# Expert tiles: small ones first, conversion inside the own tile, gathers paced by TensorE and set between the scatters

## What was changed

The schedule puts the smaller tiles of an expert first. Blocks 1 and 2 of a tile's gate/up weights and its down weights are converted at the start of the tile itself, block 0 and the chunks of x between the row evictions of the tile before. All eight transposes stand together. TensorE raises a count 21 times in a tile's gate/up; the first six gathers wait for six values of it, ten gathers stand between and behind the four scatters. SyncE loads gate ahead of the table rows and up behind them, reads all its registers at a tile's start and no longer waits for the down weights at its end.

```diff
-            do(dve.tensor_reduce(pairs[:, :], spared[:, :, 1:LESS:2], AX.X, ALU.add))
-            do(dve.tensor_tensor(whole[:, :], tiles[:, :], halves[:, :], ALU.subtract))
-            do(dve.tensor_tensor(mark0[:, 0, :], whole[:, :], pairs[:, :], ALU.add))
-            do(dve.tensor_tensor(mark0[:, 1, :], tiles[:, :], pairs[:, :], ALU.subtract))
-            do(dve.tensor_scalar(mark[:, :, :], mark0[:, :, :], 0.0, None, ALU.max))
+            do(dve.tensor_reduce(mark[:, 1, :], spared[:, :, 1:LESS:2], AX.X, ALU.add))
+            do(dve.tensor_tensor(mark[:, 0, :], halves[:, :], mark[:, 1, :], ALU.subtract))
...
-            do(dve.tensor_scalar(smaller[:, :, :], past[:, :, :], 0.0, None, ALU.is_ge))
-            do(dve.tensor_scalar(over[:, :, :], past[:, :, :], 0.0, None, ALU.max))
+            do(dve.tensor_tensor(smaller[:, :, :], index[:, :].unsqueeze(1).to_broadcast([P, 2, SCHED_COLS]),
+                                 tile_mark[:, :, :], ALU.is_lt))
+            do(dve.tensor_tensor(over[:, :, :], index[:, :].unsqueeze(1).to_broadcast([P, 2, SCHED_COLS]),
+                                 tile_mark[:, :, :], ALU.min))
...
-        ROWS_AFTER = (0, 2, 5)
+        PACES = MC * (DC - 1)
+        GATHERS_AT_PACE = (11, 13, 15, 17, 19, 21)
+        GATHERS_BETWEEN = ((0, 9), (9, 11), (11, 13), (13, 15))
...
             def tile(t):
-                load_entries(t)
-                load_gate_up(t - 1)
-                load_rows(t - 2)
-                load_down(t - 1)
-                hold(d_loaded, 16 * t)
+                entries, expert, rows = scheduled(t, FIRST_ROW, TABLE_PAD), expert_of(t - 1), rows_of(t - 2)
+                load_entries(t, entries)
+                load_gate_or_up(t - 1, 0, expert)
+                load_rows(t - 2, rows)
+                load_gate_or_up(t - 1, 1, expert)
+                load_down(t - 1, expert)
...
+                for m in runs:
+                    if m < len(GATHERS_AT_PACE):
+                        hold(gu_pace, PACES * (t - 2) + GATHERS_AT_PACE[m])
                     pool.indirect_dma_start(
...
             def tile(t):
-                gather(t)
-                scatter(t - 2)
+                for q in range(Q):
+                    gather(t, range(*GATHERS_BETWEEN[q]))
+                    scatter(t - 2, q)
+                gather(t, range(GATHERS_BETWEEN[Q - 1][1], RUNS))
...
+            def start_of(t):                      # ScalarE
+                for j in range(1, MC):
+                    gate_up_hi(t, j)
+                for k in range(MC):
+                    down_hi(t, k)
+                for j in range(MC):
+                    silu(t, j)
             def tile(t):
-                for k in range(MC):
-                    down_hi(t - 1, k)
-                silu(t - 1, 0)
-                silu(t - 1, 1)
-                gate_up_hi(t, 0)
-                gate_up_hi(t, 1)
-                silu(t - 1, 2)
-                left_rows(t - 1, 0)
-                gate_up_hi(t, 2)
-                for c in range(DC):
-                    x_hi(t, c)
-                    if c in ROWS_AFTER:
-                        left_rows(t - 1, 1 + ROWS_AFTER.index(c))
+                start_of(t - 1)
+                for q in range(Q):
+                    left_rows(t - 1, q)
+                    for c in (2 * q, 2 * q + 1):
+                        x_hi(t, c)
+                    if q == 1:
+                        gate_up_hi(t, 0)
...
+            def weights_of(t):                    # VectorE
+                for j in range(1, MC):
+                    gate_up_lo(t, j)
+                for k in range(MC):
+                    down_lo(t, k)
             def tile(t):
-                for k in range(MC):
-                    down_lo(t - 1, k)
+                weights_of(t - 1)
                 hidden(t - 1, 0)
-                for c in range(DC // 2):
+                for c in range(DC):
                     transpose_rows(t, c)
                     if c == 0:
                         rows_to_gather(t + 1)
                 hidden(t - 1, 1)
-                for c in range(DC // 2, DC):
-                    transpose_rows(t, c)
-                gate_up_lo(t, 0)
-                gate_up_lo(t, 1)
                 hidden(t - 1, 2)
-                right_rows(t - 1, 0)
-                gate_up_lo(t, 2)
-                for c in range(DC):
-                    x_lo(t, c)
-                    if c in ROWS_AFTER:
-                        right_rows(t - 1, 1 + ROWS_AFTER.index(c))
+                for q in range(Q):
+                    right_rows(t - 1, q)
+                    for c in (2 * q, 2 * q + 1):
+                        x_lo(t, c)
+                    if q == 1:
+                        gate_up_lo(t, 0)
...
+                        if c % 2 and (n, c) != (1, DC - 1):   # TensorE, gate/up
+                            last.then_inc(gu_pace, 1)
```

More of the change, by code:

```diff
@@ L977, in schedule_stage @@
         halves = sb(mem, "halves", [P, E], F32)
-        pairs = sb(mem, "pairs", [P, E], F32)
-        whole = sb(mem, "whole", [P, E], F32)
         mark = sb(mem, "mark", [P, 2, E], F32)
-        mark0 = sb(mem, "mark0", [P, 2, E], F32)
         index = sb(mem, "index", [P, SCHED_COLS], F32)
@@ L984, in schedule_stage @@
         tile_mark = sb(mem, "tile_mark", [P, 2, SCHED_COLS], F32)
-        past = sb(mem, "past", [P, 2, SCHED_COLS], F32)
         smaller = sb(mem, "smaller", [P, 2, SCHED_COLS], F32)
@@ L1062, in _ @@
                                  own_mark[:, :, :, :].rearrange("p a c e -> p (a c) e"), AX.X, ALU.add))
-            do(dve.tensor_tensor(past[:, :, :], index[:, :].unsqueeze(1).to_broadcast([P, 2, SCHED_COLS]),
-                                 tile_mark[:, :, :], ALU.subtract))
-            do(dve.tensor_scalar(smaller[:, :, :], past[:, :, :], 0.0, None, ALU.is_ge))
-            do(dve.tensor_scalar(over[:, :, :], past[:, :, :], 0.0, None, ALU.max))
+            do(dve.tensor_tensor(smaller[:, :, :], index[:, :].unsqueeze(1).to_broadcast([P, 2, SCHED_COLS]),
+                                 tile_mark[:, :, :], ALU.is_lt))
+            do(dve.tensor_tensor(over[:, :, :], index[:, :].unsqueeze(1).to_broadcast([P, 2, SCHED_COLS]),
+                                 tile_mark[:, :, :], ALU.min))
             do(dve.tensor_tensor(lost[:, :], over[:, 0, :], over[:, 1, :], ALU.add))
@@ L1144, in experts_stage @@
         D_BANK = (banks[6:8], banks[0:2], banks[2:4], banks[6:8])
-        ROWS_AFTER = (0, 2, 5)
+        PACES = MC * (DC - 1)
+        GATHERS_AT_PACE = (11, 13, 15, 17, 19, 21)
+        GATHERS_BETWEEN = ((0, 9), (9, 11), (11, 13), (13, 15))
+        assert PACES == 21
         gu_loaded, d_loaded, entry_loaded = sem("gu_loaded"), sem("d_loaded"), sem("entry_loaded")
@@ L1154, in experts_stage @@
         down_done, left_ready, right_ready = sem("down_done"), sem("left_ready"), sem("right_ready")
+        gu_pace = sem("gu_pace")
         fence = {n: sem(f"fence2_{n}") for n in ("pool", "sp")}
@@ L1177, in scheduled, with load_entries @@
                 return sp.value_load(sched_row[0:1, bass.ds(SCHED_WORDS * t + word, 1)], min_val=0, max_val=most)
-            def load_entries(t):
-                first_row = scheduled(t, FIRST_ROW, TABLE_PAD)
+            def load_entries(t, first_row):
                 wait(sp, rows_made, t)
@@ L1185, in load_entries, with rows_of, load_rows @@
                                  ).then_inc(entry_loaded, 16)
-            def load_rows(t):
-                first_row = scheduled(t, FIRST_ROW, TABLE_PAD)
+            def rows_of(t):
+                return (scheduled(t, FIRST_ROW, TABLE_PAD),
+                        [scheduled(t, TAIL_ROW + half, TABLE_PAD + SLOT_ROWS - HALF_QUARTER) for half in range(2)])
+            def load_rows(t, rows):
+                first_row, tail_rows = rows
                 wait(sp, scattered, 16 * Q * t)
@@ L1198, in load_rows @@
                 for half in range(2):
-                    tail_row = scheduled(t, TAIL_ROW + half, TABLE_PAD + SLOT_ROWS - HALF_QUARTER)
                     for m in range(2):
@@ L1202, in load_rows, with load_gate_or_up, load_down @@
                         sp.dma_start(entry_now[k * QUAD:(k + 1) * QUAD, Q - 1, :],
-                                     table[bass.ds(tail_row, HALF_QUARTER), :].rearrange("(r m) two -> m r two", m=2)[m, :, :]
+                                     table[bass.ds(tail_rows[half], HALF_QUARTER), :].rearrange("(r m) two -> m r two", m=2)[m, :, :]
                                      ).then_inc(entry_kept, 16)
             def expert_of(t):
-                e = sp.value_load(sched_row[0:1, bass.ds(SCHED_WORDS * t + EXPERT, 1)], min_val=0, max_val=E - 1)
+                e = scheduled(t, EXPERT, E - 1)
                 first = isinstance(t, int) and t == 0
-                only = {} if first else {"cond": sp.value_load(sched_row[0:1, bass.ds(SCHED_WORDS * t + CHANGED, 1)], min_val=0, max_val=1)}
```

(84 more changed lines are left out.)

## What the kernel has to compute

```python
x = x + attention(layernorm(x), ctx_512, ctx_512, Wc, bc)      # x (16, 512, 1024) float32
# then the part in which the change acts, on hidden = layernorm(x), 8192 rows
x2d = hidden.reshape(8192, 1024)
routing_weights, selected = top_k(softmax(x2d @ gate_kernel), 8)      # 32 experts
routing_weights = routing_weights / sum(routing_weights)
sorted_inputs = take(x2d, sort_idx // 8)                              # 65536 rows by expert
w0 = ragged_dot(sorted_inputs, gate_proj, group_sizes)                # (1024, 384) each
w1 = ragged_dot(sorted_inputs, up_proj, group_sizes)
expert_out = ragged_dot(silu(w0) * w1, down_proj, group_sizes)        # (384, 1024) each
output = sum over the 8 of a token (routing weight * its row of expert_out)
x = x + output
```

## Where the time went without the edit

| what | value |
|---|---|
| time, median of 3 runs | 9863.48 us (9860.83 to 9865.02) |
| profiled execution | 9859.24 us, span 9857.5 us |
| TensorE (PE) busy | 9198.7 us, 93% of the span |
| VectorE, ScalarE, GpSimd busy | 68%, 47%, 53% |
| PE busy in 3700:4700, 4700:5700, 5700:6700 us | 985.28, 994.60, 994.09 us |
| PE busy in 6700:7700, 7700:8700, 8700:9600 us | 982.89, 989.26, 896.74 us |
| granted TensorE clock in these six stretches | 1.00 |
| gu_raw loads, d_raw loads | 2 x 4 x 384 KB and 1536 KB for each tile that changes the expert |
| chain that ended last | PE 53%, issue 5%, DVE 4%, POOL 2%, DMA 2% |

### Its profile

How to read it: one execution, slowest core, us unless ns; L and a number is a source line. 1 busy time by engine, 2 the same in 40 slices (tenths; PEclk the granted TensorE clock), 3 DMA queues, 4 the chain that set the end, 5 groups by cost and what they waited for, 6 DMA issues and landing times.

```text
span 9857.5 us, 163648 instructions
## 1 busy us (share of the span) xinstructions
PE 9198.7 (93%) x44592; PEld 7674.0 (78%) x44593; DVE 6714.9 (68%) x11583; ACT 4621.7 (47%) x7714; POOL 5213.1 (53%) x5081
## 2 busy tenths in 40 slices
PE   7888888888887799999999999999999999999999
PEld 5666666666665688888888888888888888888888
DVE  7888888888887565666655566656666566656565
ACT  6677677667775233333333333333433333333333
POOL 2344344434443465666655566656666555655555
PEclk9999999999998899999999999999999999999999
DMA  2111111111110455555544555545555454654554
GB/s 76 36 38 36 36 36 40 36 36 36 42 36 27 102 123 110 111 117 125 125 107 107 111 129 113 112 105 123 125 115 113 105 113 107 131 114 110 110 119 95
DMA packets 582616, 884.13 MB, mean 90 GB/s; under 512 B 321809, under 2 KB 395537, under 8 KB 582034
## 3 DMA queue, kind: packets, MB, share of 16 engines
q0 software_dynamic: 209920, 604.72, 27.8%
q1 hardware_dynamic: 372242, 274.31, 10.9%
HBM read 1031.23 MB, written 375.92 MB: 143 GB/s over the span
## 4 chain that ended last, share of the span: by engine, by line
PE 53%; issue 5%; DVE 4%; POOL 2%; DMA 2%; ACT 1%; SPq 1%; POOLq 0%; DVEq 0%; ACTq 0%
PE bank L1473 35%; PE bank L1494 18%; POOL xg L1266 2%; DMA out_rows<-rows_out,entry_now 2%; DVE gu_lo L1390 1%; POOL out_rows L1278 1%; DVE xT L1379 1%; DVE h L1402 1%; DMA xg<-xn_rows,gather_row 0%; DVE xT_lo L1384 0%; DVE h_hi L1405 0%; DVE h_lo L1407 0%; DMA entry_now<-slot_table 0%; ACT gated L1323 0%; SPq L1194 0%
## 5 line engine op out<-in xcount | busy, mean ns | idle before, releaser
L1266 POOL DMA_INDIRECT xg<-xn_rows,gather_row x2304 | 2957.0, 1283 | 2460.7 <-DVE xT L1379 1796.9
L1473 PE MATMUL bank<-xT_hi,gu_hi 128*128 128x512 f32 (+2 forms) x6912 | 2560.6, 370 | 100.6 <-DVE xT_lo L1384 91.5
L1473 PE MATMUL bank<-xT_hi,gu_lo 128*128 128x512 f32 (+2 forms) x6912 | 2545.6, 368 | 2.6 <-issue 2.6
L1473 PE MATMUL bank<-xT_lo,gu_hi 128*128 128x512 f32 (+2 forms) x6912 | 2545.4, 368 | 0.0
L1323 ACT ACTIVATE gated<-bank 128x512 f32<-128x512 f32 x432 | 258.6, 599 | 3105.6 <-PE bank L1473 3105.6
L1473 PEld LDWEIGHTS bank<-xT_hi,gu_hi 128*128 128x128 f32 x6912 | 1299.6, 188 | 294.0 <-issue 78.3
L1473 PEld LDWEIGHTS bank<-xT_hi,gu_lo 128*128 128x128 f32 x6912 | 1299.9, 188 | 162.0 <-issue 3.0
L1473 PEld LDWEIGHTS bank<-xT_lo,gu_hi 128*128 128x128 f32 x6912 | 1300.3, 188 | 156.8
L1402 DVE TENSOR_TENSOR h<-bank,gated 128x512 f32<-128x512 f32 x432 | 297.6, 689 | 1555.3 <-ACT gated L1323 1555.3
L1494 PE MATMUL bank<-d_hi,h_hi 128*128 128x512 f32 x3162 | 1247.1, 394 | 52.4 <-DVE h_lo L1407 52.4
L1494 PE MATMUL bank<-d_hi,h_lo 128*128 128x512 f32 x3162 | 1236.6, 391 | 0.0
(11 more groups left out here) (161 smaller groups left out, 15270.3 us busy)
## 6 DMA issues: line engine op xcount, KB each, us to landing
gu_raw<-in_L_ffn_gate_proj SPq DMA_DIRECT2D x576, 384.0 KB
gu_raw<-in_L_ffn_up_proj SPq DMA_DIRECT2D x576, 384.0 KB
d_raw<-in_L_ffn_down_proj SPq DMA_DIRECT2D x144, 1536.0 KB
xg<-xn_rows,gather_row POOLq DMA_INDIRECT x2304
x_t<-in_x SPq DMA_DIRECT2D x64, 512.0 KB
out_rows<-x SPq DMA_DIRECT2D x64, 512.0 KB, 2.6
xn_rows<-xn SPq DMA_DIRECT2D x64, 512.0 KB
entry_in<-slot_table SPq DMA_DIRECT2D x580, 4.0 KB
```

Source lines behind the costliest of these rows:

```text
L1266: pool.indirect_dma_start(out=xg[:, m, :], out_offset=None, in_=quarter_rows, in_offset=bass.IndirectOffsetOnAxis(ap=gather_row[:, m:m + 1 ...
L1473: last = nc.tensor.matmul(bank[:, 0:cols], w[:, c, n, j * P:(j + 1) * P], v[:, c, 0:cols], start=(c == 0 and w is gu_hi and v is xT_hi), s ...
```

## A guess before measuring

The prediction took TensorE to bound the expert stage; 20 us won in small tiles, 5 us lost to block 0's conversion and 8 us won at expert changes gave 23 us won, 9840 us, range 9805 to 9890.

## On the chip

The edit cost 2.1% of the run time.

| kernel | time, median | beside its own runs of before |
|---|---|---|
| before | 9863.07 us (9857.41 to 9868.13, 8 runs) | |
| after | 10071.11 us (10048.12 to 10091.84, 8 runs) | ratio 1.021, 95% interval 1.0199 to 1.0221 |

The change makes the kernel 208 us slower. The profiled execution has a span of 10089.6 us against 9857.5 us, so the two traces differ by 232 us.

A forecast was written before the change was run, and what follows sets the result against it.

The forecast's parts named there:

- the sum for the forecast: Expert stage: 20 us won in small tiles, less 5, plus 8, makes 23 us won and 9840 us.
- TensorE is the bound and the change leaves its work alone: Expert stage, 3700 to 9600 us: TensorE busy 5843 of 5900 us at full clock; matmuls, columns, bytes and conversions unchanged.
- Won: 23 us in sum, by shorter waits for VectorE: TensorE's waits for VectorE: about 49 small tiles at 0.4 us give 20 us; 20 - 5 + 8 = 23 us won.
- Lost: 0.1 us in each small tile, 5 us: Small tiles: converting block 0 between row evictions just ahead of first use may stop TensorE 0.1 us each, 5 us.
- Won: 8 us at changes of the expert: Where an expert's weights change: longer waits, perhaps 8 us, become shorter, since a full tile now hides the load.
- The way to the other side: GpSimd's loop: Gathers, scatters, landing, transposes: 41 us against 38, 3 us in 20 to 25 tiles, about 9905 us; slower chance 0.18.
- The clock: TensorE in the expert stage: taken at full clock, with no term for time at a lower clock.

## Looking back

### Why the prediction was wrong

The main cause of the outcome is that the four row scatters stand between the sixteen gathers of a tile. With that alone put back the changed kernel took 9834.0 us instead of 10071.1; with that alone added to the kernel before, that one took 10162.5 us instead of 9862.2. The gathers of a tile then take 36.5 us to issue instead of 26.8, their last rows come when VectorE has already nothing else to do, and h, which stands behind the transposes, comes late for TensorE. There is one buffer for the gathered rows, so gather, landing, transposes and the next gather make a loop. A 384-row tile gives it 37.4 us of TensorE's work; in a run of such tiles it took 51.7 and 48.9 us. TensorE's stops grew by 176 us, and its matmuls, for 220 us instead of 29 at the lower clock, took 56 us more.

The step that failed: the sum for the forecast had no term for this loop. The loop stood beside it as a rival, at 41 us, with 9905 us as its price, which lay outside the stated range of 9805 to 9890 us.

Point by point:

- **TensorE is the bound and the change leaves its work alone.** Right, and it is why the loss could be counted: the time lost over the bare matmuls, in stops and at the lower clock, rose from 123 to 353 us, and that difference is the one of the spans.
- **Won: 23 us in sum, by shorter waits for VectorE.** For the whole change this is wrong. The rest of the change, without the interleaving, won 28.2 us (9834.0 against 9862.2), but that the totals are near is luck, as the terms were off: a 384-row tile was put at 0.6 us lost, 0.4 of it to be had in 49 tiles, from one tile that was the first of its run. In a run the second lost 2.6 and the third 4.3 us. With the change less its interleaving they lose 0.9 us each, which is worth 111 - 44 = 67 us, and about half of that is given back: 512-row tiles lose 0.33 instead of 0.05 us (21 us), and the second tile of the stage, now a small one, loses 15.7 us where it lost 1.9. The other 448-row tiles lose 0.3 us, not 0.5.
- **Lost: 0.1 us in each small tile, 5 us, by converting block 0 just ahead of its first use.** The wait came and was mis-sized. With the scatters behind the gathers TensorE waited for that conversion 48 times, 0.42 us each, 20 us together.
- **Won: 8 us at changes of the expert, as small tiles go first.** No run shows this term, and the traces speak against it. With the small tiles last again the changed kernel took 10074.4 us against 10071.1, within the spread of either. Before, the 512- and 448-row tiles lost some 12 us in all, so little was to be had outside the 384-row tiles; small tiles first cost the second tile of the stage 14.9 us where with them last it lost 2.1.
- **The way to the other side: GpSimd's loop, about 41 us against 38, 3 us in 20 to 25 tiles, 9905 us.** This is the mechanism that happened, held for unlikely (slower by over 0.2% had a chance of 0.18) and mis-sized. The 9905 us are 9840 plus 65, so they keep the 23 us that the text calls gone; without them it would have been 9930. The issue of sixteen gathers and four scatters was put at 33.4 us from mean durations of the kernel before. It measured 36.5 us on average and 41.6 us in the run of small tiles shown (6279.96 to 6321.55), as single instructions were held by VectorE for up to 10 us. Landing and resuming took 3.9 and 1.2 us, where the 41 us left some 2 for both with no row behind them, and the transposes 5.0 us, so the loop was 51.7 us. The second and third 384-row tiles of a run lost 8.3 and 11.2 us, not 3, and a late tile passed its delay on to the 448-row tile behind (5.1 us in seven of them).
- **What the mean could not show.** The gather's mean fell with the change, from 1283 to 1256 ns, while 31 of 2880 gathers and scatters grew to over 7 us. In that trace they do so only where five weight conversions of VectorE run without a gap, 8 us, and where a GpSimd instruction begins 0.5 or 0.6 us ahead of them, in 31 of 49 such cases; in the order of before the conversions stood in shorter groups apart from each other. With short pauses between them the changed kernel took 9945.2 us: so about 126 of the 237 us that the interleaving costs in the changed kernel go with the long holds. The other 111 us come without any long hold. That they come by the scatters' own issue (1.97 us each, and 0.3 us to the next instruction) and their waits for evicted rows is argued from the issue of 35.6 against 26.8 us; no run divides them. And without the interleaving the same conversions, with no pauses, fall on scatters, for which nobody waits: no GpSimd DMA instruction took over 3.72 us there, and the kernel was faster than before.
- **The clock.** Put at nothing. After a stop of TensorE the granted clock was 0.60 over 4 us, and 33 matmuls took 1.9 us longer than at full clock. Over the stage the same matmuls kept TensorE busy for 6333.8 us instead of 6277.9, so 56 of the 232 us between the two traces are time at the lower clock; with the scatters behind the gathers the busy time was 6276.9 us.

What stays open: how much of the 28 us won comes from the pacing, and how much from the conversion order; that was not run. Nor was the order of the tiles turned back without the interleaving, where its cost at the start of the stage might weigh. The old conversion order with the new loads took 10257.3 us, but there ScalarE waited 668.5 us for the up weights, so it says nothing on the conversions by themselves.

### What to carry to other kernels

Before work is put between the issues of a gather, write down the loop that the gather closes (issue, landing, the consumer, the buffer's release), with longest and not mean durations, and hold it against the shortest tile and not the mean one; a run of short tiles decides. Then ask what slack stands between the last landing and its consumer: here one scatter inside was free and four cost 237 us. An off-path engine's long unbroken stretch of instructions belongs beside the other engine's issue that nobody waits for.

### What the runs showed of the hardware

- A gather of usually 1.0 us on GpSimd lasted 9.3 us, and a scatter of usually 1.6 us 10.0 us, while VectorE ran tensor_tensor instructions from SBUF back to back, across the ends of several of them. All 31 began 0.5 or 0.6 us ahead of the first weight conversion; 18 others that began there took 1.6 to 2.2 us. Begun 0.1 us behind the first conversion's start, they took 3.1 to 3.7 us. Waits of VectorE for its own result between them, which lengthened two of its groups by 0.2 to 0.3 us each, brought the longest down to 4.4 us. The Trainium skill, page "SBUF — State Buffer", section "SBUF: two separate sides", calls the shared ports a lock that is held for one whole instruction. The trace differs: a single instruction of GpSimd stayed blocked over five of VectorE's, so here the stretch without a gap is what has to be reckoned.
- The block has a small counterpart on VectorE. In the changed kernel with the scatters behind the gathers, the cast to h_hi took 0.43 us each of the 201 times that GpSimd was idle, and 0.66 us on average the 83 times that a GpSimd instruction began or ended meanwhile. It stands on TensorE's path; that fits the 0.25 us that a 512-row tile takes longer there (49.43 us at the least against 49.18 before), though no run took it away.
- Stops of TensorE cost twice: with 255 us of them instead of 79, the lower clock level was granted for 220 us instead of 29.
- Twenty-one more semaphore increments by TensorE in each tile cost nothing that can be seen: 144 gate/up matmuls took 32.64 us before and 32.64 after.
